# A low part moved to GpSimd, five split tiles instead of four, and one gather buffer instead of two

**Profiler page.** The page is one execution under the profiler, slowest core; times in us unless marked ns, Lnnn a source line. Parts: engine busy times, 40 slices in busy tenths (PEclk is TensorE's granted clock), DMA queues, the critical chain, the costliest instruction groups (busy, mean ns, idle before and its releaser), DMA issues.

```text
span 1302.2 us, 11855 instructions
## 1 busy us (share of the span) xinstructions
PE 1177.8 (90%) x3800; PEld 717.9 (55%) x3800; DVE 1145.1 (88%) x780; ACT 561.3 (43%) x607; POOL 852.8 (65%) x531
## 2 busy tenths in 40 slices
PE   0045899999999999999999999999999999999978
PEld 0022565666556666656665566666556655666546
DVE  2035899999999999999999999999999999999972
ACT  0020544444544444444454444445444545444434
POOL 6766577887777777778787777777775555452210
PEclk9997999999999999999999999999999999999989
DMA  5399999898899988899989998898889988986110
GB/s 116 52 217 237 209 241 240 216 239 236 204 235 211 227 239 212 212 223 242 230 210 214 239 243 212 212 219 238 212 216 234 238 203 223 230 208 147 42 44 1
DMA packets 203790, 261.20 MB, mean 201 GB/s; under 512 B 71458, under 2 KB 83810, under 8 KB 202899
## 3 DMA queue, kind: packets, MB, share of 16 engines
q1 hardware_dynamic: 150000, 183.13, 55.6%
q10 hardware_dynamic: 43744, 74.74, 24.4%
q0 software_dynamic: 9984, 2.58, 2.1%
HBM read 257.63 MB, written 9.51 MB: 205 GB/s over the span
## 4 chain that ended last, share of the span: by engine, by line
PE 56%; DVE 21%; ACT 7%; POOL 6%; issue 6%; DMA 2%; ACTq 1%; DVEq 0%; POOLq 0%
PE z_ps L536 22%; PE z_ps L482 11%; DVE s_low L826 10%; POOL emb L434 6%; PE z_ps L512 6%; DVE prod_ps L801 6%; DVE prod L815 5%; PE z_ps L500 4%; PE z_ps L501 4%; ACT s_high L645 3%; PE z_ps L528 2%; PE z_ps L520 2%; PE z_ps L521 2%; DMA x_pair<-x_scratch 2%; ACT x_dup L667 1%
## 5 line engine op out<-in xcount | busy, mean ns | idle before, releaser
L454 POOL TENSOR_TENSOR plow<-prod,p_high 128x1024 fp32r<-128x1024 f32 x128 | 307.7, 2409 | 281.3 <-ACT p_high L654 280.3
L536 PE MATMUL z_ps<-prod,w 128*128 128x512 f32 x1024 | 463.4, 595 | 0.0
L815 DVE TENSOR_TENSOR prod<-x_pair,x_dup 128x2048 f32<-128x2048 f32 x192 | 438.2, 2282 | 8.6 <-DMA x_pair<-x_scratch 6.6
L645 ACT CAST s_high<-prod_ps 128x1536 fp32r<-128x1536 f32 (+1 forms) x192 | 249.5, 1300 | 398.3 <-DVE prod_ps L801 391.8
L434 POOL DMA_INDIRECT emb<-tbl,ids_all x312 | 308.5, 989 | 114.3 <-issue 107.1
L801 DVE TENSOR_TENSOR prod_ps<-x_pair,x_dup 128x1536 f32<-128x1536 f32 (+1 forms) x192 | 304.1, 1584 | 24.0 <-ACT x_dup L668 9.7
L536 PEld LDWEIGHTS z_ps<-prod,w 128*128 128x128 f32 x1024 | 195.2, 191 | 196.9 <-issue 186.0
L826 DVE TENSOR_TENSOR s_low<-prod_ps,s_high 128x1536 fp32r<-128x1536 f32 (+1 forms) x192 | 268.0, 1396 | 10.4 <-ACT s_high L645 10.3
L482 PE MATMUL z_ps<-x_shift,w 128*128 128x512 f32 x372 | 172.4, 601 | 79.2 <-DVE x_shift L849 77.1
L500 PE MATMUL z_ps<-s_high,w_hi 128*128 128x512 f32 x448 | 203.3, 454 | 12.9 <-ACT s_high L645 6.7
L443 POOL TENSOR_TENSOR x_shift<-x_shift,x_rep 128x1536 f32<-128x1536 f32 x58 | 200.8, 3467 | 0.4
(11 more groups left out here) (81 smaller groups left out, 677.7 us busy)
## 6 DMA issues: line engine op xcount, KB each, us to landing
x_pair<-x_scratch SPq DMA_DIRECT2D x96, 512.0 KB, 8.0
x_shift<-x_scratch SPq DMA_DIRECT2D x60, 768.0 KB
x_pair<-x_scratch ACTq DMA_DIRECT2D x180, 256.0 KB, 7.6
x_pair<-x_scratch SPq DMA_DIRECT2D x64, 384.0 KB, 6.4
x_pair<-x_scratch ACTq DMA_DIRECT2D x120, 192.0 KB, 7.3
x_rep<-x_scratch SPq DMA_DIRECT2D x186, 78.0 KB
x_pair<-x_scratch SPq DMA_DIRECT2D x64, 128.0 KB, 7.5
tail_a<-x_scratch SPq DMA_DIRECT2D x93, 64.0 KB, 2.9
```

Of the source, the lines that this page charges most:

```text
L454: nc.gpsimd.tensor_tensor(plow[:, at:at + 2, :], prod[:, at:at + 2, :], p_high[:, 2 * j:2 * j + 2, :].bitcast(FP32), ALU.subtract).then_in ...
L536: last = nc.tensor.matmul(z_ps[l][:, :], w_32[:, plain_at(l, t), :], prod[:, U_SLOT[k] + t - a, :], start=False, stop=False)
L645: nc.scalar.copy(s_high[:, g % 2, 0:b - a, :], prod_ps[:, 0:b - a, :]).then_inc(s_hs, 1)
L815: nc.vector.tensor_tensor(prod[:, at:at + b - a, :], x0_pair[:, s % 2, a:b, :], x_in(l, s)[:, :].unsqueeze(1).to_broadcast([S, b - a, N]), ...
```

**Timings so far.**

- time, median of 3 runs: 1303.07 us (1303.05 to 1303.56)
- the profiled execution's own time: 1303.97 us
- its span: 1302.2 us
- TensorE busy (matmul): 1177.8 us, 90%
- VectorE busy: 1145.1 us, 88%
- GpSimd busy: 852.8 us, 65%
- ScalarE busy: 561.3 us, 43%
- mean moved by DMA: 201 GB/s

**Task.**

```python
e = jnp.stack([tbl_0[ids[:, 0]], ..., tbl_38[ids[:, 38]]], axis=1)      # 1024 x 39 x 16
x0 = xk = e
for idx, (W, b) in enumerate(params):                                   # three layers, 128 outputs each
    z = jax.nn.relu(jnp.einsum('bhd,bkd,hks->bsd', x0, xk, W) + b[None, :, None])
    if idx != 2:
        xk, rest = z[:, :64, :], z[:, 64:, :]                           # rest goes to the sums
        direct.append(rest)
    else:
        direct.append(z)
z = jnp.sum(jnp.concatenate(direct, axis=1), axis=-1)                   # 1024 x 256
h = jnp.concatenate([z, dense_ctx], axis=1)
h = jnp.maximum(h @ W_top1 + b_top1, 0.0)
h = jnp.maximum(h @ W_top2 + b_top2, 0.0)
y = h @ W_top3
```

**Patch.** GpSimd makes the low part of layer 0's tail, in its first 32 rows, for steps from 3 on, instead of VectorE. The last tile is loaded into both halves of the partitions, so its high and low parts have the form of the other tiles, with weights laid out to match. PG has five tiles (parts of two and three) and UG seven (four and three). One buffer takes the gathers where two did, so that each chunk's gathers wait for the store of the chunk before; the indices of half the chunks are held at a time; the gathers are spread anew over the places; the scratch for dynamic DMA is 2,048 instead of 4,096.

```diff
-SG = ((0, 3), (7, 10), (18, 20))
-PG = (3, 7)
-UG = ((10, 14), (14, 18))
+SG = ((0, 3), (8, 11), (18, 20))
+PG = (3, 8)
+PSUB = ((3, 5), (5, 8))
+UG = ((11, 15), (15, 18))
...
 def gathers_at(n):
-    return 0 if n >= 8 * (CHUNKS - 2) else 3 if n % 2 == 0 else 6 if n % 8 == 7 else 7
+    if n >= 8 * (CHUNKS - 2):
+        return 0
+    return ((0, 0, 0, 9, 6, 9, 6, 9) if n < 8 else (0, 7, 4, 7, 4, 7, 4, 6))[n % 8]
...
-    ids_all = sb("ids_all", [CHUNK, CHUNKS, F], I32)
-    emb = sb("emb", [CHUNK, 2, F * D])
+    ids_all = sb("ids_all", [CHUNK, CHUNKS // 2, F], I32)
+    emb = sb("emb", [CHUNK, F * D])
...
-    prod = sb("prod", [S, 16, N])
+    prod = sb("prod", [S, 17, N])
...
     def load_last(eng, i, part):
-        eng.dma_start(x0_pair[0:HALF, i % 2, LAST, :],
-                      bass.AP(x0_dram.tensor, 2 * LAST * PITCH + i * N, [[0, HALF], [1, N]])
+        eng.dma_start(x0_pair[:, i % 2, LAST, :],
+                      bass.AP(x0_dram.tensor, 2 * LAST * PITCH + i * N, [[0, S], [1, N]])
...
-                    if f == 0 and c >= 2:
-                        pool.wait_ge(s_st, stored(c - 2))
+                    if f == 0 and c >= 1:
+                        pool.wait_ge(s_st, stored(c - 1))
+                    if f == 0 and c == CHUNKS // 2:
+                        pool.wait_ge(s_ids, 32)
...
+            def tail_low(s):
+                pool.wait_ge(s_th, s + 1)
+                nc.gpsimd.tensor_tensor(tail_parts[0:QUAD, :], tail_a[0:QUAD, :], tail_parts[0:QUAD, :].bitcast(FP32),
+                                        ALU.subtract).then_inc(s_tl[1], 1)
...
             def lows(n, j):
-                at = P_SLOT[n % 2] + 2 * j
+                a, b = (t - PG[0] for t in PSUB[j])
+                slots = slice(P_SLOT[n % 2] + a, P_SLOT[n % 2] + b)
                 pool.wait_ge(s_hp, g_p(n, j))
-                nc.gpsimd.tensor_tensor(plow[:, at:at + 2, :], prod[:, at:at + 2, :],
-                                        p_high[:, 2 * j:2 * j + 2, :].bitcast(FP32), ALU.subtract).then_inc(s_lp, 1)
+                nc.gpsimd.tensor_tensor(plow[:, slots, :], prod[:, slots, :], p_high[:, a:b, :].bitcast(FP32),
+                                        ALU.subtract).then_inc(s_lp, 1)
...
                 else:
+                    if l == 1 and FIRST_POOL0 <= s + 1 < STEPS:
+                        tail_low(s + 1)
                     gather(g - g // 3)
...
# TensorE, s_highs and s_lows: the last tile as the others, with two products
+                    nc.tensor.matmul(z_ps[l][:, :], w_hi[:, w, :], x, start=(t == 0), stop=False)
                     if t < LAST:
-                        nc.tensor.matmul(z_ps[l][:, :], w_hi[:, w, :], x, start=(t == 0), stop=False)
                         nc.tensor.matmul(z_ps[l][:, :], w_lo[:, w, :], x, start=False, stop=False)
...
+                    w = (w_lo if t == LAST else w_hi)[:, split_at(l, t), :]
+                    last = nc.tensor.matmul(z_ps[l][:, :], w, s_low[:, slot, t - a, :], start=False, stop=(t == LAST))
...
# VectorE
-                last = nc.vector.tensor_tensor(s_low[:, g % 2, 0:full, :], prod_ps[:, 0:full, :],
-                                               s_high[:, g % 2, 0:full, :].bitcast(FP32), ALU.subtract)
-                if b > LAST:
-                    last = nc.vector.tensor_tensor(s_high[HALF:S, g % 2, full, :], prod_ps[0:HALF, full, :],
-                                                   s_high[0:HALF, g % 2, full, :].bitcast(FP32), ALU.subtract)
-                last.then_inc(s_ls, 1)
+                nc.vector.tensor_tensor(s_low[:, g % 2, 0:b - a, :], prod_ps[:, 0:b - a, :],
+                                        s_high[:, g % 2, 0:b - a, :].bitcast(FP32), ALU.subtract).then_inc(s_ls, 1)
...
-                if l == 1 and FIRST_POOL0 <= s + 1 < STEPS:
-                    tail_low(s + 1)
...
-    nc = bacc.Bacc("TRN2", target_bir_lowering=False, num_devices=1, dynamic_dma_scratch_size=4096)
+    nc = bacc.Bacc("TRN2", target_bir_lowering=False, num_devices=1, dynamic_dma_scratch_size=2048)
```

More of the change, by code:

```diff
@@ L120, in build @@
     ring_ptr = nc.sbuf_base
-    prod = sb("prod", [S, 16, N])
-    plow = nc.alloc_sbuf_tensor_at("plow", [S, 16, N], FP32R, offset=ring_ptr)
+    prod = sb("prod", [S, 17, N])
+    plow = nc.alloc_sbuf_tensor_at("plow", [S, 17, N], FP32R, offset=ring_ptr)
     s_high = sb("s_high", [S, 2, SMAX, N], FP32R)
@@ L134, in build @@
     w_t3 = sb("w_t3", [128, J2 // 128])
-    P_SLOT = (0, 4)
-    U_SLOT = (8, 12)
+    P_SLOT = (0, 5)
+    U_SLOT = (10, 14)
     def plain_at(l, t):
@@ L192, in build @@
     s_w, s_w32, s_bias = sem("weights_staged"), sem("weights_loaded"), sem("biases_loaded")
-    s_xz, s_ws, s_wp = sem("x0_pads_zeroed"), sem("weights_worked"), sem("weights_ready")
-    s_emb, s_st = [sem("emb_gathered_even"), sem("emb_gathered_odd")], sem("x0_stored")
+    s_ws, s_wp = sem("weights_worked"), sem("weights_ready")
+    s_emb, s_st = sem("emb_gathered"), sem("x0_stored")
     s_cp = sem("x0_copied")
@@ L200, in build @@
     s_p0 = [sem("layer0_products_ready_dve"), sem("layer0_products_ready")]
-    s_th, s_tl = sem("tail_high_ready"), sem("tail_low_ready")
+    s_th, s_tl = sem("tail_high_ready"), [sem("tail_low_ready_dve"), sem("tail_low_ready")]
     s_l0f, s_l0 = sem("layer0_tiles_used"), sem("layer0_done")
@@ L262, in made0, with tail_lows @@
         return (s_p0[0], made * s + k + 1) if s < FIRST_POOL0 else (s_p0[1], made * (s - FIRST_POOL0) + k + 1)
+    def tail_lows(s):
+        return (s_tl[0], s + 1) if s < FIRST_POOL0 else (s_tl[1], s - FIRST_POOL0 + 1)
     def copied(c):
@@ L295, in _, with load_ids @@
         def _(sp):
-            sp.dma_start(ids_all[:, :, :], ids.rearrange("(c p) f -> p c f", p=CHUNK)).then_inc(s_ids, 16)
+            def load_ids(half):
+                rows = ids[half * B // 2:(half + 1) * B // 2, :]
+                sp.dma_start(ids_all[:, :, :], rows.rearrange("(c p) f -> p c f", p=CHUNK)).then_inc(s_ids, 16)
+            load_ids(0)
             full = S * TILES0
@@ L314, in store @@
                 f0, f1, at = piece
-                e = emb[:, c % 2, :].rearrange("b (f d) -> b f d", d=D)
+                e = emb[:, :].rearrange("b (f d) -> b f d", d=D)
                 sp.dma_start(bass.AP(x0_dram.tensor, (at + f0) * PITCH + c * CHUNK * D, [[D, CHUNK], [PITCH, f1 - f0], [1, D]]),
@@ L367, in _ @@
             sp.wait_ge(s_st, stored(0))
-            sp.wait_ge(s_xz, 1)
             load_shifts(0)
@@ L385, in _ @@
                 load_outer(sp, 1, part)
-            sp.wait_ge(s_emb[1], 16 * F)
+            sp.wait_ge(s_emb, 16 * F)
             for piece in PIECES:
@@ L397, in _ @@
                 if q == 0 and c < CHUNKS:
-                    sp.wait_ge(s_emb[c % 2], 16 * F * (c // 2 + (c % 2)))
+                    sp.wait_ge(s_emb, 16 * F * c)
+                    if c == CHUNKS // 2 - 1:
+                        load_ids(1)
                 for part in range(len(PARTS)):
@@ L430, in gather @@
                     c, f = divmod(done[0], F)
-                    if f == 0 and c >= 2:
-                        pool.wait_ge(s_st, stored(c - 2))
-                    landed = s_emb[c % 2] if c else s_first[next(k for k, n in enumerate(FIRST_BATCHES) if f < n)]
-                    pool.indirect_dma_start(emb[:, c % 2, f * D:(f + 1) * D], None, tables[f][:, :],
-                                            bass.IndirectOffsetOnAxis(ap=ids_all[:, c, f:f + 1], axis=0)).then_inc(landed, 16)
+                    if f == 0 and c >= 1:
+                        pool.wait_ge(s_st, stored(c - 1))
+                    if f == 0 and c == CHUNKS // 2:
+                        pool.wait_ge(s_ids, 32)
+                    landed = s_emb if c else s_first[next(k for k, n in enumerate(FIRST_BATCHES) if f < n)]
+                    pool.indirect_dma_start(emb[:, f * D:(f + 1) * D], None, tables[f][:, :],
+                                            bass.IndirectOffsetOnAxis(ap=ids_all[:, c % (CHUNKS // 2), f:f + 1], axis=0)).then_inc(landed, 16)
                     done[0] += 1
@@ L488, in layer0_tail @@
                 pe.wait_ge(s_th, s + 1)
-                pe.wait_ge(s_tl, s + 1)
+                pe.wait_ge(*tail_lows(s))
                 nc.tensor.matmul(z_ps[0][:, :], w_tail[0:TAIL, :], tail_of(s)[2][0:TAIL, :],
@@ L516, in p_highs @@
                 for t in range(*PG):
-                    if (t - PG[0]) % 2 == 0:
-                        pe.wait_ge(s_hp, g_p(n, (t - PG[0]) // 2))
+                    for j, (first, _) in enumerate(PSUB):
+                        if t == first:
+                            pe.wait_ge(s_hp, g_p(n, j))
                     w, x = split_at(l, t), p_high[:, t - PG[0], :]
@@ L525, in p_lows @@
                 for t in range(*PG):
-                    if (t - PG[0]) % 2 == 0:
-                        pe.wait_ge(s_lp, g_p(n, (t - PG[0]) // 2))
+                    for j, (first, _) in enumerate(PSUB):
+                        if t == first:
```

(26 more changed lines are left out.)

**Predicted.** It took a chain of TensorE's unbroken stretch and a ScalarE-VectorE relay, 35.7 us a turn, as the bound; 5 to 6 us saved over 31 turns, less 0 to 6 us for the single buffer, gave 1299 us, range 1288 to 1310.

**After the run.** Change in run time: +5.6%.

The changed kernel took 1377.02 us (median of 4; 1376.24 to 1380.78) beside 1303.32 us of the kernel before: a ratio of 1.0561, 95% interval 1.0546 to 1.0575. The profiled execution has a span of 1374.4 us, 72 us over the 1302.2 of before.

What follows compares the result with a forecast made beforehand.

Steps and rivals of the forecast that it cites:

- One tile per place goes from full precision to three fast products: TensorE's stretch of the chain of waits: 0.16 us less per place, about 0.17 per turn, 31 turns, 5 to 6 us.
- VectorE, freed of the tail's low, brings little time: VectorE loses the tail's low, 1.49 us a turn, and the half-height low; little of it returns as time.
- GpSimd's dearer work, some 3.6 us a turn, just fits: GpSimd's two lows at 3.47 instead of 2.40, tail's low about 1.5, against 4.3 us per turn in which lows waited.
- 0 to 6 us for the single buffer, at the borders between chunks of gathers and in the start: Waits for the store at six chunk borders and once in the start: 0 to 6 us together.
- The strongest way to the other side, the tail's low coming late because GpSimd stalls: GpSimd stalls at chunk borders; each border and the start cost some 2 us, about 1311 us; slower by over 0.2%: 0.25.

**Why the prediction was wrong.**

I forecast 1299 us in a range of 1288 to 1310, and 1377 us came. The main cause of the loss is that the changed arrangement of the gathers used up GpSimd's idle time, so that in the turns with gathers (a turn is one place of layer 2 and then one of layer 1) GpSimd, not TensorE, set the pace. With two buffers, all indices, the old spread and the old scratch put back, and the rest of the change kept except that layers 1 and 2 shared one set of weights for room, the kernel took 1300.6 us, a ratio of 0.9966.

- **One tile per place goes from full precision to three fast products, 0.16 us less on TensorE per place, about 0.17 a turn, 5 to 6 us in all: held.** Turns without gathers went from 35.73 to 35.57 us. The run with the gathers put back came out 0.34% faster than the kernel before, 4.4 us.
- **VectorE, freed of the tail's low, brings little time: held.** It fell from 35.21 to 33.30 us busy in 36, while turns without gathers became 0.16 us shorter, no more than the tile's move accounts for. With the tail's low alone moved back to VectorE they still lasted 35.57 us.
- **GpSimd's dearer work, some 3.6 us a turn, just fits: held, but only with the gathers spread as before.** The low of three tiles took 3.50 us instead of 2.40 and the tail's low 1.27, so the added work was 2 x 1.10 + 1.27 = 3.5. With ten gathers that makes 33.9 us of a turn of 35.6. I took the gathers from a window of the kernel before, and the change moves them.
- **0 to 6 us for the single buffer, at the borders between chunks of gathers and in the start: this step failed.** The arrangement costs about 78 us on the changed kernel. In the runs that put its parts back step by step:
  - The spread that came with the single buffer (no gathers at a chunk's border, up to 15 in a turn at first and 11 later) cost 40 us of turns when it was put alone onto the kernel with two buffers. I did not add up GpSimd's turn with 11 or 15 gathers. Its products and lows take 21.4 us and each gather 1.25: 21.4 + 13.75 = 35.2 us and 21.4 + 18.75 = 40.2, against 35.6.
  - The wait for the store, which I did price, was the small part: with one buffer instead of two under the same spread and the same scratch of 4,096 the ratio rose from 1.0275 to 1.0335, about 8 us.
  - The scratch of 2,048, for which the prediction has no term, makes GpSimd stand idle ahead of a gather about every 14 gathers. Put back to 4,096 in the changed kernel it gave 27 to 30 us, 11.5 of them by the trace in the start, where that run also loads one set of weights less; with two buffers and spare time on GpSimd it cost 10, nearly all in the start.
- **The strongest way to the other side, the tail's low coming late because GpSimd stalls: the right mechanism, at a sixth of its size.** TensorE waited 12.5 us for that low in the 90 us from 198 us on. I saw it at six borders and in the start and gave some 2 us to each; it took hold of most turns, because a GpSimd queue with no slack carries a delay on. With the tail's low alone moved back to VectorE the 23 gathering turns took 29.0 us less in the trace, and the kernel 24.7 by the medians.

The parts don't add: the arrangement alone on the kernel before costs 33 us, the added GpSimd work alone costs nothing, both together cost 73. My range took the two as separate terms.

Nor did I count a lower clock of TensorE. In the changed kernel its granted clock stood at 1.2 GHz for 34 us of the 23 gathering turns, and it was busy 825.1 us in them; with the gathers put back the clock stayed at 2.4 GHz there, and the same matmuls took 807.5. The clock fell seven times, each time in or right behind a wait of TensorE for GpSimd of 2.6 to 6.7 us. So up to 17.6 of the 65 us by which these turns differ are the lower clock.

What stays open is how much the buffer alone costs: halving only the number of buffers, with the old spread kept, was not tried.

**What to carry to other kernels.**

Before work is moved to an engine that looks half idle, add up that engine's queue for the fullest turn of the kernel as it will be, not for an average window of the kernel as it is: 65% busy over the span became 34 of 35.6 us in a turn once two lows had grown and a third had been added. When one change adds work to an engine and also regroups its other work, price the two together, since each spends the slack that the other counts on. A smaller buffer isn't free because its wait is short: the order of gathers that came with it here cost 40 us, and the wait itself about 8.

**What the runs showed of the hardware.**

GpSimd's indirect gathers of 128 rows of 64 bytes follow each other every 1.25 us (0.94 busy, 0.30 between), but at regular counts the engine stands idle, mostly for 2 to 8 us, and the profile names no cause. The landings do: in all 22 such gaps for which the traces have the landing of the gather just before, the next gather began 0.66 to 0.67 us after it with a scratch of 2,048 and 0.83 us after it with 4,096, whether that landing had taken 2.2 us or 8.6. It took 2.2 to 2.6 us where the DMA engines were at most 0.15 busy in its first 2 us, and 4.4 to 8.6 where they were full. With a scratch for dynamic DMA of 2,048 and one buffer this came about every 14 gathers, with 4,096 every 28; with two buffers it came at the 28th gather of a chunk with 4,096 and at the 14th and the 28th with 2,048. The Trainium skill's page "DMA: Bandwidth & Descriptors", section "Terms", says that GpSimd's DMAs write their descriptors to rings in SBUF. The doubled distance with the doubled scratch agrees with a wait for room in such a ring, until the gathers before have landed; no run here shows the ring itself.

VectorE took 1.48 us (median) for the tail's low in the kernel before, but 0.68 in all ten cases in which GpSimd did no arithmetic beside it. At 644.17 us it began inside a GpSimd low that ran from 642.70 to 645.12, and ended 0.55 us after it:

```profile
642.70 2.42 POOL L454 TENSOR_TENSOR plow<-prod,p_high 128x1024 fp32r<-128x1024 f32 x1
644.17 1.50 DVE L859 TENSOR_TENSOR tail_parts<-tail_a,tail_parts 32x512 fp32r<-32x512 f32 x1
```

The Trainium skill's page "SBUF — State Buffer", section "SBUF: two separate sides", says that VectorE and GpSimd share one pair of ports as an exclusive lock: of a VectorE operation with two inputs in SBUF and a GpSimd operation that reads SBUF, the one that starts first holds it for the whole instruction. This trace agrees: the 1.50 us are the 0.95 left of the GpSimd instruction and 0.55 of its own. In all 21 cases that began inside a GpSimd low, VectorE ended 0.55 or 0.56 us after that low, whether it had taken 0.78 us or 1.50.
